# ScalarE's order in a pipelined mixer: where the first decay differences of the next batch stand

## The edit

In ScalarE's part of a step, the call that takes the differences of chunk 0 of batch b+1 moves from ahead of `slope_bc` to behind `copy_ext`. The other engines' programs are the same.

```diff
                 if has(b, 1):
                     gelu(*f, 0)
                     slope_x(*f, 0)
-                    lower_arg(*f, 0)
                     slope_bc(*f)
                 if has(b, -1):
                     copy_h2t(*t)
...
                 if has(b, -1):
                     copy_ext(*t)
+                if has(b, 1):
+                    lower_arg(*f, 0)
                 if has(b, 0):
                     inverse_std(mv, log_h, rstd, var_ready, log_ready, rstd_ready, x1_ready, b)
```

## The program it belongs to

```python
h = layernorm(x) * (1 + ca) + sa
zxbcdt = h @ W_in1.T                       # x, B, C and dt
conv = prelu(conv1d(xBC))                  # four taps
A_cumsum = cumsum(softplus(dt) * A)        # by chunk and head
Lmat = exp(segsum(A))                      # exp(cs[l] - cs[s]), lower triangle
Y_diag = einsum('bcln,bcsn,bhcls,bcshp->bclhp', C, B, Lmat, X)
...                                        # chunk states, Y_off
h = gelu(h @ W_in2.T) * Y
x = x + ga * (layernorm(h) * ln_g + ln_b) @ W_in3.T
# then: router, two of eight experts for each token, second residual
```

## The kernel as it stood

| quantity | value |
|---|---|
| median of three runs | 718.64 us (717.6 to 720.83) |
| profiled execution, its own time | 725.54 us |
| its span | 723.8 us |
| TensorE matmul busy | 599.2 us (83%) |
| VectorE busy | 549.8 us (76%) |
| ScalarE busy | 478.3 us (66%) |
| GpSimd busy | 431.7 us (60%) |
| mean granted TensorE clock | 0.908 of full speed |

### Its profile

The page is one execution under the profiler, slowest core; times in us unless marked ns, Lnnn a source line. Parts: engine busy times, 40 slices in busy tenths (PEclk is TensorE's granted clock), DMA queues, the critical chain, the costliest instruction groups (busy, mean ns, idle before and its releaser), DMA issues. The chain is left out here.

```text
span 723.8 us, 18221 instructions
## 1 busy us (share of the span) xinstructions
PE 599.2 (83%) x5034; PEld 519.2 (72%) x5034; DVE 549.8 (76%) x2152; ACT 478.3 (66%) x1229; POOL 431.7 (60%) x456
## 2 busy tenths in 40 slices
PE   6659999999999999998989975159999999999300
PEld 3557887778777778876877754149999999989300
DVE  3536898898889877987877875439988888988365
ACT  3557786768777766876867752248888888878300
POOL 2212326766675764667477657707777777767674
PEclk9878999999999989999999975569999999999755
DMA  5142334444433443453345340447777776766199
GB/s 204 54 147 88 119 90 148 141 127 118 148 121 106 141 151 105 115 152 119 97 130 157 117 122 31 112 127 193 204 198 195 199 199 192 202 183 186 44 377 319
DMA packets 89654, 108.19 MB, mean 149 GB/s; under 512 B 11330, under 2 KB 66244, under 8 KB 87540
## 3 DMA queue, kind: packets, MB, share of 16 engines
q1 hardware_dynamic: 70708, 81.68, 39.7%
q0 software_dynamic: 8768, 18.24, 7.3%
q10 hardware_dynamic: 10112, 7.49, 3.2%
HBM read 77.27 MB, written 23.80 MB: 140 GB/s over the span
## 5 line engine op out<-in xcount | busy, mean ns | idle before, releaser
L1634 POOL DMA_INDIRECT pair_out<-yb,target x144 | 146.5, 1017 | 62.6 <-issue 43.6
L718 POOL DMA_INDIRECT lists<-ext,pos x128 | 131.7, 1029 | 34.7 <-issue 33.9
L791 ACT ACTIVATE seg<-csb,cs 128x128 f32<-128x128 f32 x256 | 81.7, 391 | 81.4 <-DMA csb<-cs_rows 58.8
L90 PE MATMUL bank<-hs_hi,w_up_hi 128*128 128x256 f32 x288 | 88.7, 308 | 0.8
L92 PE MATMUL bank<-hs_hi,w_up_lo 128*128 128x256 f32 x288 | 82.3, 286 | 0.0
L91 PE MATMUL bank<-hs_lo,w_up_hi 128*128 128x256 f32 x288 | 82.1, 285 | 0.0
L1709 PE MATMUL bank<-wo_sb,act_t 128*128 128x128 f32 x576 | 77.5, 278 | 2.5 <-DVE act_t L1753 2.5
L90 PE MATMUL bank<-tap_x_hi,h_hi 128*128 128x256 f32 x256 | 76.9, 301 | 0.0
L681 POOL TENSOR_TENSOR xd<-xc,dec_in 128x256 f32<-128x256 f32 x48 | 29.2, 623 | 78.1 <-issue 39.8
L91 PE MATMUL bank<-tap_x_lo,h_hi 128*128 128x256 f32 x256 | 75.7, 296 | 0.0
L92 PE MATMUL bank<-tap_x_hi,h_lo 128*128 128x256 f32 x256 | 75.6, 295 | 0.0
(11 more groups left out here) (259 smaller groups left out, 1754.9 us busy)
## 6 DMA issues: line engine op xcount, KB each, us to landing
w1b<-w SPq DMA_DIRECT2D x72, 258.0 KB
csb<-cs_rows SPq DMA_DIRECT2D x16, 1024.0 KB, 4.8
xb<-lists SPq DMA_DIRECT2D x72, 132.0 KB
pair<-pair_out SPq DMA_DIRECT2D x16, 512.0 KB, 10.0
ecs<-ecs_rows SPq DMA_DIRECT2D x32, 192.0 KB, 3.4
xa<-u SPq DMA_DIRECT2D x16, 256.0 KB, 4.5
xr<-u SPq DMA_DIRECT2D x16, 256.0 KB, 3.0
c_both<-bc_t SPq DMA_DIRECT2D x32, 128.0 KB
```

The lines of the kernel that those rows point to most:

```text
L90: pe.matmul(out, left_hi, right_hi, start=start, stop=False)
L718: pool.indirect_dma_start(out=g.lists, out_offset=bass.IndirectOffsetOnAxis(ap=pos[q][:, k, c:c + 1], axis=0), in_=ext[:, c, :], in_offset ...
L791: last = act.activation(seg[c % 2][:, h, :], csb[q][:, m, :], ACT.Relu, bias=cs[q][:, m:m + 1])
L1634: pool.indirect_dma_start(out=g.pair_out, out_offset=bass.IndirectOffsetOnAxis(ap=target[q][:, s:s + 1], axis=0), in_=yb[q][:, s, :], in_o ...
```

## On the chip

Faster: a run takes 2.6% less time than it did.

The kernel takes 700.87 us (median of four runs, 700.12 to 702.38), against 719.11 us before (717.60 to 720.83). The ratio is 0.974, with a 95% interval of 0.970 to 0.978: some 18 us less, where 7 were forecast. The profiled execution of after took 701.56 us. The one of before took 725.54 us, longer than all four timed runs of before, so the two traces lie 24 us apart and not 18.

What follows compares the result with a forecast made beforehand. The prediction took TensorE to set the pace in the mixer, so the gain was its waits hanging on ScalarE's order: 718.6 less some 7 (router) and 1 (sel) gives 710.5, stated as 711.5 us, between 704.5 and 717.5.

Steps and rivals of the forecast that it cites:

- this wait: In the step read, ScalarE stood 3.07 us for the broadcast csb, with bc_sloped, h2_t and the second gelu queued behind.
- the work is nearly free at its new place: On ScalarE, csb has long landed there; the differences push log_h from 218.24 to about 218.47 us, hardly later.
- The router's wait on h2_t: TensorE's router matmul waits 7.9 us in 8 steps for ScalarE's copy; nearly all of it should go.
- the sum: Whole kernel: 718.6 us less some 7 and 1 gives 710.5; 711.5 said, allowing for waits moving to sel or xc.
- The waits on sel: TensorE's ranks wait 5.8 us in 9 steps through VectorE's softplus-and-choose chain; only 1 us counted as gained.
- The way to slower: Late decays and second x_sloped delay xc: 0.5 us more in 16 steps, about 726 us less router gains; slower 0.07.

## Review

### Why the prediction was too small

The forecast had the direction. It said 711.5 us, between 704.5 and 717.5, and 700.87 were measured, below that range. (718.6 less 7 and 1 is 710.6 and not the 710.5 that it wrote; nothing hangs on it.)

- **The main cause** of the gain is that ScalarE no longer stands in front of its other producers until the transfer of csb (the cumulative sums, spread over all partitions) lands, with the 1.28 us of differences to do behind it. It stood there 58.8 us, 16 times, up to 5.4 us. With the old order kept, but the differences of chunk 0 read from a constant tile and so without a wait, the kernel took 701.01 us. With the new order and only the wait put back in front of bc_sloped (the scaled B and C rows, which VectorE takes) it took 709.18 us, where before took 721.57 us beside it: the wait by itself makes up some 40% of the gain, and the work that is late behind it the rest. The forecast had this wait in view, and it was right that the work is nearly free at its new place: log_h, the next instruction there, slipped by 0.17 us beside the end of the second gelu's input, where 0.23 were worked out.
- **The router's wait on h2_t**, the copy that ScalarE makes for its matmul, was to lose nearly all of its 7.9 us. It did: none is left in the steps.
- **The step that failed is the sum.** It took the change to be worth what TensorE's waits on h2_t and on sel, VectorE's marks of the experts chosen, lose in the steady steps, 7 us and 1 us. The traces have three things beside these. The step that fills the pipeline is 3.9 us shorter: TensorE's waits there of 2.4 us on bc_t, which VectorE makes from bc_sloped, and of 1.7 us on xc, the convolved x, are gone. With this step alone changed the kernel took 715.93 us against 718.30, 2.4 us less. The granted clock also counts: before had three stretches of about half clock in the steps, in which 6.8 us of full-speed time are missing, while after held 1.00 from 60 to 396 us. The three intervals with these stretches were 3.4 us longer than in after, so about half of it shows in the time; no run changed the clock alone. And the intervals with the router's matmul lost 11.4 us, some 3.5 more than its waits; why stays open.
- **The waits on sel** were counted with 1 us of 5.8. They fell by 1.9 us, so the term was small but not far off. What it hid is how firmly ScalarE's work behind the second gelu holds that chain. With the differences moved only as far as behind h2_t, the router's wait was gone just the same and ScalarE hardly waited for csb (0.8 us), but the waits on sel rose to 13.2 us and the kernel took 714.50 us. A place behind h2_t alone would have missed most of the gain; the place behind the exponentials had all of it.
- **The way to slower**, late decays and a longer wait on xc, did not come: that wait went from 3.6 to 2.3 us. What it lost lies in the filling step; in the steady steps it stayed at some 2 us.

In a step of before, TensorE had finished h2_t's input at 262.42 us, and the copy still started behind the differences, at 265.14 us. The Trainium skill, "PSUM — Partial Sum Buffer", section "Engine vs sequencer instructions", has ScalarE's queue as strictly first in, first out. The trace agrees.

TensorE's granted clock was 0.51 of full speed from 266 to 273 us of before, behind a router wait of 1.46 us, and 1.00 from 60 to 396 us of after. The Trainium skill, "TensorE: Matmul & The Clock Gate", in Part 1 on the clock gate, says that the default state is throttled and activity releases it, with levels of 1.2 and 2.4 GHz. The trace agrees with the levels. The rows tie the falls to TensorE's idle time only loosely, as the next but one section shows.

### What to carry to other kernels

An instruction that waits for a transfer holds up all that its engine has behind it, so the question for a move is not only how long the instruction is but what it waits for and which producers stand behind it. Find a place where the transfer has landed anyway, and check all consumers of the producers behind, not only the one with the largest wait: here there were two paths to TensorE, and freeing one left the time on the other. A place without the wait is not yet a good one: the same 1.28 us cost nothing in front of bc_sloped once the wait was out (701.01 us), and most of the gain behind h2_t, ahead of the exponentials (714.50 us). Add to the sum what the steady steps don't show, the filling of the pipeline and the clock of the pacing engine.

### What was not expected of the hardware

TensorE's clock fell behind router waits of 0.85, 1.46 and 2.08 us (at 165, 264 and 340 us of before), but not behind one of 1.34 us at 367 us, nor behind waits on sel of 1.31 and 1.29 us. Each fall lasted between 3 and 7 us, while the engine was busy all through. With only the filling step changed, there were again three falls, behind router waits of 2.11, 1.28 and 1.30 us. With the router's wait gone but the waits on sel at 13.2 us, three falls were seen in the steps, behind waits on sel of some 1.5 us, so the falls are not bound to one wait. In the three traces without a fall in the steps, from 60 us on (after, the old order with the constant tile, the new order with the wait put back), no wait of TensorE there was longer than 1.01 us. Why one wait is followed by a fall and a longer one is not stays open.
